# Placing the odd query pairs by transfers, linear attention's numerators ahead of the query sum, and another order in the filling steps

**Trace summary.** How to read it: one execution, slowest core, us unless ns; L and a number is a source line. 1 busy time by engine, 2 the same in 40 slices (tenths; PEclk the granted TensorE clock), 3 DMA queues, 4 the chain that set the end, 5 groups by cost and what they waited for, 6 DMA issues and landing times.

```text
span 697.4 us, 11782 instructions
## 1 busy us (share of the span) xinstructions
PE 566.8 (81%) x4224; PEld 384.8 (55%) x4224; DVE 460.2 (66%) x954; ACT 344.3 (49%) x503; POOL 283.2 (41%) x305
## 2 busy tenths in 40 slices
PE   2664778979797979798888979797978677899994
PEld 1554555747474747475656656565655444455552
DVE  5226578787878777787878787878777852234344
ACT  5220235646364646364545455554645545655551
POOL 4454304336353536262626262626161422232344
PEclk9987889999898989898989898989897978999998
DMA  7632101010202010101010101111000000113232
GB/s 273 143 99 59 40 0 55 2 53 3 67 4 66 6 64 7 62 9 62 12 58 24 45 24 47 31 39 48 7 24 1 24 16 16 46 49 117 90 120 91
DMA packets 24650, 34.94 MB, mean 50 GB/s; under 512 B 5080, under 2 KB 10840, under 8 KB 24600
## 3 DMA queue, kind: packets, MB, share of 16 engines
q1 hardware_dynamic: 23880, 33.85, 15.2%
q10 hardware_dynamic: 720, 0.43, 0.2%
HBM read 23.51 MB, written 8.65 MB: 46 GB/s over the span
## 4 chain that ended last, share of the span: by engine, by line
PE 55%; DVE 20%; issue 12%; POOL 4%; ACT 4%; SPq 3%; DMA 2%; POOLq 0%; DVEq 0%; ACTq 0%
PE FR L1039 19%; PE BK L1205 8%; PE BK L1039 6%; PE SC L1163 5%; DVE q_grp L849 5%; PE FR L1121 5%; DVE nmax L900 4%; PE SC L1190 4%; DVE q_grp L848 4%; PE FR L1097 2%; PE FR L1250 2%; DVE lin_tm L812 2%; POOL rs L546 2%; POOL c_fm L551 2%; PE BK L1222 1%
## 5 line engine op out<-in xcount | busy, mean ns | idle before, releaser
L658 ACT ACTIVATE probs<-SC 128x1024 f32<-128x1024 f32 x128 | 130.7, 1021 | 91.1 <-PE SC L1190 91.0
L900 DVE TENSOR_REDUCE nmax<-SC 128x4 f32<-128x1024 f32 x128 | 156.1, 1220 | 26.9 <-PE SC L1163 25.8
L1205 PE MATMUL BK<-probs,v_aug 128*32 128x256 f32 x1024 | 81.6, 443 | 0.6 <-ACT probs L658 0.6
L482 POOL TENSOR_TENSOR rs<-ve,minus_half 128x2 f32<-128x2 f32 x16 | 11.2, 701 | 164.0 <-DVE nm L942 164.0
L1163 PE MATMUL SC<-k_blk,q_grp 48*128 48x512 f16 x256 | 54.4, 422 | 15.7 <-DVE nmax L900 15.4
L1121 PE MATMUL FR<-ident,lin_tm 128*128 128x128 f32 x64 | 16.8, 414 | 61.3 <-DVE lin_tm L812 61.3
L1190 PE MATMUL SC<-q_grp,k_blk 64*128 64x256 f16 x512 | 54.0, 292 | 3.7 <-ACT q_grp L616 1.8
L463 POOL TENSOR_TENSOR att_fm_l<-att_raw,att_fm_h 128x512 fp32r<-128x512 f32 x16 | 20.5, 1278 | 80.4 <-ACT att_raw L634 80.4
L728 ACT ACTIVATE probs<-SC,b_ff 128x512 f32<-128x512 f32 x64 | 39.8, 686 | 22.4 <-PE SC L1356 21.7
L1039 PE MATMUL FR<-w_qkv_h,xs_fm_h 128*128 128x512 f32 x64 | 29.8, 466 | 23.0 <-POOL xs_fm_l L427 13.8
L1205 PEld LDWEIGHTS BK<-probs,v_aug 128*32 128x32 f32 x1024 | 29.2, 121 | 33.0 <-issue 23.6
(11 more groups left out here) (170 smaller groups left out, 1660.7 us busy)
## 6 DMA issues: line engine op xcount, KB each, us to landing
x_fm<-in_x_fm SPq DMA_DIRECT2D x16, 256.0 KB, 3.0
c_fm<-in_c_fm SPq DMA_DIRECT2D x16, 256.0 KB, 3.6
x_tm<-in_x_tm SPq DMA_DIRECT2D x16, 256.0 KB, 2.7
x_kept<-x2b SPq DMA_DIRECT2D x16, 256.0 KB, 2.2
x_tm<-x_kept SPq DMA_DIRECT2D x16, 256.0 KB, 2.7
out<-c_fm SPq DMA_DIRECT2D x16, 256.0 KB, 2.0
k_blk<-k_rope SPq DMA_DIRECT2D x128, 16.0 KB, 1.8
cos_t<-rope_tables SPq DMA_DIRECT2D x1, 896.0 KB
```

The lines of the kernel that those rows point to most:

```text
L658: act.activation(probs[:, j % 4], SB[:], ACT.Exp, scale=SCALE).then_inc(s_exp, 1)
L900: dve.tensor_reduce(nmax[:, t, :, 2 * q:2 * q + 2], SA[:].rearrange("p (s f) t -> p s f t", s=2), AX.X, ALU.max, negate=True).then_inc(s_m ...
L1205: mm = pe.matmul(BK[q // 2][HP * k:HP * (k + 1), (q % 2) * T:(q % 2 + 1) * T], v_aug[b % NB][:, t, HC * q + k], probs[:, j % 4, k], start= ...
```

**Timings so far.**

- median of 3 runs: 702.24 us (699.44 to 704.75)
- profiled execution, own time: 699.2 us
- its span: 697.4 us
- TensorE matmul busy: 566.8 us, 81%
- VectorE busy: 460.2 us, 66%
- ScalarE busy: 344.3 us, 49%
- GpSimd busy: 283.2 us, 41%
- mean granted TensorE clock: 0.905 of full speed

**Task.**

```python
# x, ctx: (16, 256, 256) f32; pos: (16, 256, 2)
def linear_attention(x):            # 32 heads of 8
    q, k, v = split(relu(x @ qkv_weight.T))
    vk = einsum('bnhe,bnhd->bhed', concat([v, ones]), k)
    vk_q = einsum('bhed,bnhd->bnhe', vk, q)
    return (vk_q[..., :D] / (vk_q[..., D:] + 1e-15)) @ proj_weight.T + proj_bias
def cross_attention(x, ctx, pos):   # 16 heads of 16
    q, k, v = x @ Wq.T, ctx @ Wk.T, ctx @ Wv.T
    q, k = rope2d(q.astype(f16), pos), rope2d(k.astype(f16), pos)   # tok * cos + rot(tok) * sin
    return softmax(q @ k.T * 0.25) @ v @ Wo.T + bo
x = layernorm(x + linear_attention(x))
x = layernorm(x + cross_attention(x, ctx, pos))
x = layernorm(x + gelu(x @ U1 @ V1 + b1) @ U2 @ V2 + b2)
```

**Modification.** The four adds of the query sum become one add over all 128 partitions, which leaves the odd pairs (partitions 32 to 63 and 96 to 127) where they were computed; two transfers then put them beside the even ones (`place_q`), and `scores1` waits for those from its second chunk on. On VectorE the order is now `lin`, row maximum 6, query sum. The first norm's product of mean and reciprocal deviation moves from VectorE to GpSimd. The store of `x2` no longer waits for its own landing. In the filling steps GpSimd adds the residual bias before it rotates keys, and the keys of batches 0 and 1 are placed in other steps.

```diff
--- before.py
+++ after.py
@@ -141,6 +141,7 @@
         mv1 = sb("mv1", [P, TT, 2])
         ve1 = sb("ve1", [P, TT])
         mr1 = sb("mr1", [P, TT])
+        nm1 = sb("nm1", [P, TT])
         nm2 = sb("nm2", [P, TT])
         rs1 = sb("rs1", [P, TT])
         x1_tm = sb("x1_tm", [P, TT, C])
@@ -209,7 +210,8 @@
         s_x_tm = [sem(f"s_x_tm{i}") for i in range(2)]
         s_k_placed = [sem(f"s_k_placed{i}") for i in range(NB)]
         s_k_const = sem("s_k_const")
-        s_x2_out = sem("s_x2_out")
+        s_q_placed = [sem(f"s_q_placed{i}") for i in range(NB)]
+        s_x2_out = [sem(f"s_x2_out{i}") for i in range(2)]
         s_x2_in = [sem(f"s_x2_in{i}") for i in range(2)]
         s_out = [sem(f"s_out{i}") for i in range(2)]

@@ -261,7 +263,7 @@
             eng.sem_inc(s_apart, 1)

         N_W_REST = 8
-        N_K_DMA = 8
+        N_K_DMA, N_Q_DMA = 8, 2
         FIRST = -3

         def on(i):
@@ -269,7 +271,7 @@

         def key_batch(b):

-            return b + 3 if b < -1 else b + 2 if b >= 0 else -1
+            return b + 2 if b >= 0 else {FIRST: 0, -1: 1}.get(b, -1)
         LAST = B - 1

         def flat(ap):
@@ -318,6 +320,14 @@
                             sp.dma_start(
                                 k_blk[n % NB][dst:dst + D2].rearrange("p (c e) f t -> p c e f t", e=2)[:, :, e, f],
                                 k_rope[src:src + D2]).then_inc(s_k_placed[n % NB], 16)
+
+            def place_q(n):
+
+                sp.wait_ge(s_q_rope, n + 1)
+                grp = q_grp[n % NB][:].rearrange("p (c e) t -> p e c t", e=2)
+                for s in range(2):
+                    src, dst = TR * s + PR, TR * s
+                    sp.dma_start(grp[dst:dst + PR, 1], grp[src:src + PR, 0]).then_inc(s_q_placed[n % NB], 16)

             def stage_in(k, dst, name):
                 sp.dma_start(dst, a[name]).then_inc(s_stage[k], 16)
@@ -374,18 +384,21 @@
             def keep(q):

                 sp.wait_ge(s_x2b, q + 1)
-                sp.dma_start(a["x2"][q], x2b[:, q % 2]).then_inc(s_x2_out, 16)
-                sp.wait_ge(s_x2_out, 16 * (q + 1))
+                sp.dma_start(a["x2"][q], x2b[:, q % 2]).then_inc(s_x2_out[q % 2], 16)

             for b in range(FIRST, B):
                 if b >= -2 and on(b + 4):
                     load_x_fm(b + 4)
                 if b >= -1 and on(b + 3):
                     load_c(b + 3)
-                if on(key_batch(b)):
+                if b == -2:
+                    place_k(0)
+                if b >= -1 and on(key_batch(b)):
                     place_k(key_batch(b))
                 if on(b - 2):
                     keep(b - 2)
+                if on(b + 2):
+                    place_q(b + 2)
                 if b >= -2 and on(b + 4):
                     load_x_tm(b + 4)

@@ -405,9 +418,12 @@
                                  y_out[:, h]).then_inc(s_out[h], 16)
             sp.wait_ge(s_proj_ev, B)
             for h in range(2):
+                sp.wait_ge(s_x2_out[h], 16)
                 fetch(0, h)
             keep(LAST - 1)
             keep(LAST)
+            for h in range(2):
+                sp.wait_ge(s_x2_out[h], 16 * (B // 2))
             with sp.Fori(0, NFB - 1) as i:
                 ffn_block(i)
             ffn_block(NFB - 1, more=False)
@@ -466,8 +482,10 @@
             def rstd1(n):
                 if n == 0:
                     pool.wait_ge(s_half, 1)
-                pool.wait_ge(s_ve1, n + 1)
+                pool.wait_ge(s_ve1, 2 * n + 2)
                 pool.tensor_tensor(rs1[:], ve1[:], minus_half[:], ALU.pow).then_inc(s_rs1, 1)
+                pool.wait_ge(s_rs1, n + 1)
+                pool.tensor_tensor(mr1[:], nm1[:], rs1[:], ALU.mult).then_inc(s_mr1, 1)

             def residual2(n):

@@ -489,7 +507,7 @@
             def keep_x2(q):

                 pool.wait_ge(s_x2, 2 * q + 2)
-                wait(pool, s_x2_out, 16 * (q - 1))
+                wait(pool, s_x2_out[q % 2], 16 * (q // 2))
                 pool.tensor_tensor(x2b[:, q % 2], x2_tm[:],
                                    b_ff2[:].unsqueeze(1).broadcast_to([P, TT, C]), ALU.add).then_inc(s_x2b, 1)

@@ -503,13 +521,17 @@
                     split_x(m + 1)
                 if on(p):
                     att_lo(p)
-                if on(key_batch(b)):
+                if b < 0:
+                    residual_bias(m)
+                if b == -2:
+                    rope_k(0)
+                if b >= -1 and on(key_batch(b)):
                     rope_k(key_batch(b))
                 if on(q):
                     keep_x2(q)
                 if on(n):
                     residual2(n)
-                if on(m):
+                if b >= 0 and on(m):
                     residual_bias(m)
                 if on(key_batch(b + 1)):
                     split_c(key_batch(b + 1))
@@ -842,12 +864,8 @@

                 wait(dve, s_s2_mm, NQ * (n - 2))
                 dve.wait_ge(s_q_part, 2 * n + 2)
-                grp = q_grp[n % NB][:].rearrange("p (c e) t -> p e c t", e=2)
-                for s in range(2):
-                    src, dst = TR * s + PR, TR * s
-                    dve.tensor_tensor(grp[dst:dst + PR, 0], q_cos[dst:dst + PR], q_sin[dst:dst + PR], ALU.add)
-                    ins = dve.tensor_tensor(grp[dst:dst + PR, 1], q_cos[src:src + PR], q_sin[src:src + PR], ALU.add)
-                ins.then_inc(s_q_rope, 1)
+                dve.tensor_tensor(q_grp[n % NB][:].rearrange("p (c e) t -> p e c t", e=2)[:, 0], q_cos[:], q_sin[:],
+                                  ALU.add).then_inc(s_q_rope, 1)

             def lint(n):

@@ -875,11 +893,7 @@
             def stats1(n):
                 stats(y1, (s_proj_ev, n + 1), st1, s_st1, mv1, s_mv1, 2 * n)
                 dve.tensor_scalar(ve1[:], mv1[:, :, 1], LN_EPS, None, ALU.add).then_inc(s_ve1, 1)
-
-            def norm1_shift(n):
-
-                dve.wait_ge(s_rs1, n + 1)
-                dve.scalar_tensor_tensor(mr1[:], mv1[:, :, 0], -1.0, rs1[:], ALU.mult, ALU.mult).then_inc(s_mr1, 1)
+                dve.tensor_scalar(nm1[:], mv1[:, :, 0], -1.0, None, ALU.mult).then_inc(s_ve1, 1)

             def ev_x1(n):

@@ -960,8 +974,6 @@

                 if on(n1):
                     row_max(n1, 2)
-                if on(n):
-                    norm1_shift(n)
                 if on(p):
                     att_norm(p)

@@ -985,13 +997,13 @@
                     row_max(n1, 5)
                 if on(p):
                     add2(p)
+                if on(m):
+                    lin(m)
+
+                if on(n1):
+                    row_max(n1, 6)
                 if on(n):
                     rope_q_sum(n)
-
-                if on(m):
-                    lin(m)
-                if on(n1):
-                    row_max(n1, 6)

                 if on(m):
                     lint(m)
@@ -1048,7 +1060,7 @@

             def q1(m):

-                wait(pe, s_v2_ev, m if m < 3 else m - 1)
+                wait(pe, s_v2_ev, m if m < 2 else m - 1)
                 feature_major(BK[0], w_qkv1, 0, xs_fm).then_inc(s_q1_mm, 1)

             def kv1(m, t):
@@ -1157,6 +1169,8 @@
                 if c == 0:
                     pe.wait_ge(s_k_placed[n % NB], 16 * N_K_DMA * (n // NB + 1))
                     pe.wait_ge(s_q_rope, n + 1)
+                if c == 1:
+                    pe.wait_ge(s_q_placed[n % NB], 16 * N_Q_DMA * (n // NB + 1))
                 wait(pe, s_max, NQ * n + c)
                 for s in range(2):
                     rows = slice(TR * s, TR * s + SR)
```

More of the change, by code:

```diff
@@ L987, in step @@
                     add2(p)
-                if on(n):
-                    rope_q_sum(n)
                 if on(m):
@@ L994, in step @@
                     row_max(n1, 6)
+                if on(n):
+                    rope_q_sum(n)
                 if on(m):
```

**After the run.** Faster: a run takes 12.8% less time than it did.

The kernel after took 612.79 us (611.63 to 614.32) beside 703.5 us before: a ratio of 0.872, 95% interval 0.868 to 0.876, or 13% less. It lies inside the forecast range and 12 us under the forecast. The profiled execution took 611.6 us, its span is 609.8 us. TensorE is busy 531.0 us of it instead of 566.8 with the same 4224 matmuls, and the mean granted clock is 0.966 instead of 0.905.

What follows compares the result with a forecast made beforehand. TensorE was taken to bound full steps apart from one hole; thirteen full steps at about 5.5 us (71 us) plus 7 us for the fill, off 703.5 us, gave 625 us, range 610 to 652 us.

Steps and rivals of the forecast that it cites:

- That the hole in TensorE lengthens the step and is paid for twice: Full step: TensorE waits 4.16 us for linear attention's divisions behind the query sum, then runs 6.4 us at about half clock.
- The sum of a step: Each full step was to lose about 3.9 + 2.9 - 1.2, about 5.5 us; thirteen full steps give 71 us.
- 3.9 for the hole: Full step: divisions ahead of the query sum end near 312.7 us, so only some 0.3 us of TensorE's 4.16 us wait stays.
- 2.9 for the clock: After TensorE's wait in a full step: 6.4 us at clock 0.50 and 0.58, where full speed needs about 3.5 us.
- 1.2 given back: Full step: row maximum 6 and the single add delay the eviction of the divisions' transpose; projection may wait up to 1 us.
- What the gain was put down to: Full step, VectorE: putting the divisions ahead of the query sum closes all but some 0.3 us of TensorE's 4.16 us wait.
- The cost of the adds: VectorE, behind the divisions: the new single add costs 0.4 us, or 1.4 us beside a busy GpSimd.
- The fill, 7 us: All filling steps gain 7 us: residual bias held behind key rotation until 36.66 us, and four slow query adds, one 2.47 us.
- Nothing from the norm product and the stores, transfers hidden: Norm product on GpSimd and stores off the wait give nothing; placed rows have about 6 us before scores' second chunk.
- The rival, a stall of 6.5 us a step on the transfers: Transfers queue behind 256 KB loads, every step's scores wait some 6.5 us, ending near 715 us; slower had chance 0.02.

**Why the prediction was right, and where it missed.**

**The main cause.** The kernel fell from 703.5 to 612.8 us because VectorE no longer keeps TensorE waiting for linear attention's divisions. Before, four query adds stood ahead of them and took 4.0 us, and TensorE was empty for 4.2 us in each full step, after which its granted clock was 0.50 and 0.58 of full speed for 6.4 us in the step looked at. With the four adds made one and moved by transfers, and nothing else changed, the kernel took 623.6 us, 78.7 us under the one before; with the new order of VectorE alone, 658.3 us; with both, 615.9 us, a ratio of 0.879 to the kernel before, against 0.872 for the whole change.

**That the hole in TensorE lengthens the step and is paid for twice:** right. Per step, TensorE's idle time fell from 4.38 to 0.81 us, and its busy time for the same matmuls from 29.64 to 27.12 us. That the clock falls because of the hole is shown: with 32 useless matmuls put into the hole of the kernel before, the clock behind it was 1.00 instead of 0.50 in the trace, and the kernel took 679.2 us, a ratio of 0.966. The Trainium skill, "TensorE: Matmul & The Clock Gate", Part 1, says that a gate passes half or all of the clock according to how busy the engine has lately been; by that rule, the traces here agree: half speed behind the hole and full speed once it is filled or gone.

**The sum of a step, 3.9 for the hole + 2.9 for the clock - 1.2 given back, about 5.5 us:** 6.1 was measured (34.03 to 27.93). The idle time gave 3.6 and the clock 2.5. The term that was mis-sized is the one given back: 1.2 us were forecast, most of it for a projection that waits for its operand's eviction, and no such wait was measured. The eviction ended at 328.02 us while TensorE was in other products. What TensorE does wait for is a row maximum, 0.48 us, which the forecast did not name; the hole itself is gone whole. I had put the sum's length against the projection without laying TensorE's own work of that time beside it. Over the 12 intervals between full steps this comes to 69.9 us, where I had 71 for 13 steps of 5.5.

**What the gain was put down to:** this step failed. The prediction said that putting the divisions ahead of the sum closes the hole, and saw in the single add only what it costs behind them, 0.4 or 1.4 us. The runs showed that the single add alone all but closes it, from 4.2 to 0.45 us (a step of 28.30 us), and that the new order takes 0.33 us a step more off that (27.97 with both, 27.93 in the kernel after). The order alone moves the hole to the projection and leaves 2.07 us of it. The two parts overlap: alone they give 79 and 44 us, both together 83.

**The cost of the adds:** the prediction priced an add at 0.4 us, or at 1.4 us beside a busy GpSimd. That GpSimd makes the difference is shown, and the two prices are the ends: in the kernel before the four took 0.40, 1.42, 1.40 and 0.74 us, and the single add takes 0.78 us in the kernel after. With GpSimd made to wait, the four old adds took 0.40 to 0.42 us each, the ones across partitions too, and the kernel took 658.8 us, a ratio of 0.939. So of the 3.6 us that the one add saves in place, 2.3 us are the contention with GpSimd (4.0 to 1.7 us) and 1.3 us three fewer instructions, each as long for 32 partitions (0.40 to 0.42 us) as for 128 (0.41 us). The Trainium skill, "SBUF — State Buffer", section "Who interferes with whom", says that a VectorE instruction with two SBUF inputs contends with a GpSimd instruction that reads SBUF; by that, the trace agrees (1.40 us beside it, 0.41 us without it).

**The fill, 7 us:** 13.95 us were measured up to the first full step, twice the forecast, and 3.7 us more behind the last one, which I had left out. The query sum was the larger part there as well: with the single add alone the first full step began 6.4 us earlier than before, with VectorE's new order too 9.4 us, and with the old order of the fill put back into the kernel after, it began 3.9 us later than in the kernel after. So some 10 of the 14 us do not come from the order of the fill. These are single executions, and two kernels that are the same up to there differed by 2.6 us. The 3.9 us hardly reach the end: that kernel took 613.9 us against 612.8, with overlapping ranges. The prediction's term for the fill named both causes and was half the size.

**Nothing from the norm product and the stores, transfers hidden:** no run speaks against either. The one add and the new order, without the norm product on GpSimd, the stores off the wait and the new fill, have a ratio whose interval overlaps that of the whole change, and no wait of TensorE for the placed rows shows in the traces, even where the transfers went out 5 us behind the sum. The rival, a stall of 6.5 us a step on the transfers, did not come.

**The total:** 625 us were forecast and 612.8 measured. The gain was 90.7 us where 77 to 78 were summed: some 7 us more in the fill, 4 us behind the last full step, the full steps as summed (69.9 against 71: that this is so close is partly luck, since the mis-sized term was made up for by two that were a little too large and by one step too many), and the rest, about 3 us, is the difference between the profiled spans (87.6 us) and the medians.

**What to carry to other kernels.**

When a wait of TensorE is long enough for the clock to fall, price it twice: the idle time, and the busy time behind it at half speed, read from the same rows. Before moving an instruction out of the way, see why it is as long as it is: here 2.3 of 4.0 us were GpSimd's work at the same time, and 32 partitions took as long as 128 (0.41 us). A gain is worth what is left of the limit it touches: two changes that gave 79 and 44 us alone gave 83 together. A gain early in the pipeline has to be followed to the end of the kernel, since stages with holes behind it can give it back, as some 2 of 3.9 us seem to have been here.

**What the runs showed that I had not expected.**

The clock's fall depends on more than the hole's length. Behind the 4.2 us hole it fell in the steps looked at, and behind holes of 0.5 us it never did over the seven full steps of the kernel after. With holes of 1.85 us in every step (GpSimd made to wait), steps of 29.7 us at 1.00 stand beside steps of 30.7 to 32.2 us at 0.89 to 0.95; with holes of 2.07 us (the new order alone), steps of 30.07 us at 1.00 beside steps of 31.3 us at 0.95 and one of 32.58 us at 0.90. What decides between them stays open. It makes a kernel with middling holes hard to forecast to better than 1 to 2.5 us a step.

In the full steps TensorE is now the limit: 27.12 us of work in 27.93 us.
